# Second graph stage: logits out of the products that turn the state, and the second normalisation on ScalarE

**Profiler page.** How to read it: one execution, slowest core, us unless ns; L and a number is a source line. 1 busy time by engine, 2 the same in 40 slices (tenths; PEclk the granted TensorE clock), 3 DMA queues, 4 the chain that set the end, 5 groups by cost and what they waited for, 6 DMA issues and landing times. The chain is left out here.

```text
span 6146.8 us, 107920 instructions
## 1 busy us (share of the span) xinstructions
PE 5497.9 (89%) x31674; PEld 3582.1 (58%) x31674; DVE 4964.1 (81%) x9353; ACT 3352.9 (55%) x6537; POOL 1704.9 (28%) x3544
## 2 busy tenths in 40 slices
PE   9998999999899917999999994876758999999999
PEld 6666777777788815666666663543434444444444
DVE  8995444444699978999999996986858999999998
ACT  6664444444455505666666662221217878788787
POOL 3331000000254414566656662267350000000000
PEclk9999999999999969999999996997979999999999
DMA  4441000000355521222222221256352222221221
GB/s 137 136 136 54 0 0 0 0 0 0 110 177 176 174 91 62 74 72 72 73 76 72 72 72 35 86 183 234 117 190 88 68 84 82 69 84 66 88 84 48
DMA packets 359539, 528.54 MB, mean 86 GB/s; under 512 B 28000, under 2 KB 298080, under 8 KB 359424
## 3 DMA queue, kind: packets, MB, share of 16 engines
q1 hardware_dynamic: 323120, 401.16, 20.1%
q0 software_dynamic: 36304, 126.13, 6.0%
HBM read 298.06 MB, written 229.13 MB: 86 GB/s over the span
## 5 line engine op out<-in xcount | busy, mean ns | idle before, releaser
L1766 PE MATMUL t_fetched<-t_wpart,t_onehot 128*128 128x512 f32 x4096 | 1221.8, 420 | 35.9 <-DVE t_tout L1871 16.0
L1871 DVE SCALAR_TENSOR_TENSOR t_tout<-t_fetched,t_top,t_tout 128x1024 f32<-128x1024 f32 x896 | 1149.0, 1282 | 36.3 <-PE t_fetched L1766 5.1
L1766 PEld LDWEIGHTS t_fetched<-t_wpart,t_onehot 128*128 128x128 f32 x4096 | 691.7, 188 | 269.2 <-DVE t_tout L1871 131.2
L2704 DVE SCALAR_TENSOR_TENSOR f_line<-f_hinge,f_vec,f_line 128x1024 f32<-128x1024 f32 x512 | 655.0, 1279 | 79.4 <-ACT f_hinge L2582 48.0
L2194 PE MATMUL ts_fetched<-t_wpart,ts_onehot 128*128 128x512 f32 x1608 | 506.6, 449 | 166.0 <-ACT ts_onehot L2169 60.8
L604 PE MATMUL l_ps<-l_wih,l_x 128*64 128x128 f32 (+1 forms) x6144 | 544.6, 312 | 1.0 <-DVE l_ps L530 1.0
L572 ACT ACTIVATE l_act<-l_ps 128x128 f32<-128x128 f32 x1024 | 253.6, 276 | 526.0 <-PE l_ps L604 526.0
L2194 PEld LDWEIGHTS ts_fetched<-t_wpart,ts_onehot 128*128 128x128 f32 x1608 | 304.0, 207 | 317.3 <-DVE ts_tout L2262 187.4
L604 PE MATMUL l_ps<-l_whh,l_ht 128*64 128x128 f32 (+1 forms) x6144 | 488.2, 308 | 0.0
L2621 PE MATMUL f_psc<-f_x,f_wc 128*128 128x512 f32 x1024 | 483.1, 594 | 0.0
L2634 PE MATMUL f_pso<-f_fused,f_wd 128*128 128x512 f32 x1024 | 461.9, 594 | 23.1 <-DVE f_ox L2700 23.1
(11 more groups left out here) (388 smaller groups left out, 10761.9 us busy)
## 6 DMA issues: line engine op xcount, KB each, us to landing
t<-t_tout SPq DMA_DIRECT2D x128, 512.0 KB, 2.6
f_t<-t SPq DMA_DIRECT2D x64, 1024.0 KB, 5.3
g_adj<-in_adj SPq DMA_DIRECT2D x128, 256.0 KB, 3.2
g_adjt<-in_adjt SPq DMA_DIRECT2D x128, 256.0 KB, 2.8
t_x<-x_normalised SPq DMA_DIRECT2D x130, 128.0 KB, 2.4
g_x<-in_x SPq DMA_DIRECT2D x64, 256.0 KB, 2.8
x_kept<-g_x SPq DMA_DIRECT2D x64, 256.0 KB, 2.2
g_x<-x_kept SPq DMA_DIRECT2D x64, 256.0 KB, 2.8
```

The lines of the kernel that those rows point to most:

```text
L1766: mm = pe.matmul(fetched[c % RING][:, h * CH:(h + 1) * CH], one_hot[g][:, c % GRP * P:(c % GRP + 1) * P], w_part[part][:, k, h * CH:(h + 1 ...
L1871: dve.scalar_tensor_tensor(t_out[j][:, :], column[:, :], value, t_out[j][:, :], ALU.add, ALU.max)\
L2704: dve.scalar_tensor_tensor(acc[:, :], source, column(u, "bend", k), acc[:, :], ALU.mult, ALU.add)\
```

**Starting point.**

- median of 3 runs: 6146.52 us (6146.45 to 6148.37)
- profiled execution, time: 6148.58 us
- profiled execution, span: 6146.8 us
- TensorE busy, share of the span: 5497.9 us, 89%
- VectorE busy: 4964.1 us, 81%
- ScalarE busy: 3352.9 us, 55%
- GpSimd busy: 1704.9 us, 28%

**Computes.**

```python
# lstm_out: the states h, made by the stage before
logits = jnp.einsum('bth,lh->btl', lstm_out, W_lin) + b_lin
g = jax.lax.stop_gradient(jnp.argmax(logits, axis=-1).astype(lstm_out.dtype))[..., None]
w = g * lstm_out
inc = jnp.cumsum(w, axis=1)
prefix = inc - w
suffix = inc[:, -1:, :] - inc
return 2.0 * lstm_out + prefix * fw_att + suffix * bw_att
...
def _L1_gnn_ref(x, adj, W, b):
    adj = adj + jnp.eye(n, dtype=adj.dtype)[None, :, :]
    deg = adj.sum(axis=-1)
    deg_inv_sqrt = deg ** (-0.5)
    deg_inv_sqrt = jnp.where(jnp.isinf(deg_inv_sqrt), 0.0, deg_inv_sqrt)
    adj_norm = deg_inv_sqrt[:, :, None] * adj * deg_inv_sqrt[:, None, :]
    h = jnp.einsum('bnf,fo->bno', x, W)
    out = jnp.einsum('bnm,bmo->bno', adj_norm, h)
    return out + b
...
x = x + _L0_ffn_ref(_layernorm(x, axis=-1), ...)       # x2 in the kernel
x = x + _L1_gnn_ref(_layernorm(x, axis=-1), adj, ...)  # x3 in the kernel
x = x + _L1_ffn_ref(_layernorm(x, axis=-1), ...)       # xn3 is its normalised input
```

**Patch.** The logits are no longer computed by products of their own into a PSUM tile of their own. The state is now turned by ordinary matrix products against the identity with two columns of W_lin beside it, 130 columns in all, one product for each tile of nodes and half of the features; the two halves' partial logits are scaled by 2 with the state on their way out of PSUM and added up on VectorE with twice the bias in two small instructions, behind ScalarE's copy. xn3 is no longer written by VectorE as (x3 - mean) * rstd3 but by ScalarE, at the head of its round, as x3 * rstd3 + shift3; GpSimd makes shift3 = (-mean) * rstd3 with two further instructions in front of those for dinv. Two constant loads are added.

```diff
             return sems[-1]
 
         w = sb("g1_w", [P, KD, D])
-        w_lin = sb("g1_wlin", [P, KD, 2])
-        b_lin = sb("g1_blin", [P, NT, 2])
+        turn_lin = sb("g1_turnlin", [P, KD, P + 2])
+        b_lin, two_b = sb("g1_blin", [P, NT, 2]), sb("g1_twob", [P, NT, 2])
         ones_sq = sb("g1_ones_sq", [P, P])
         before = sb("g1_before", [P, P])
         after = sb("g1_after", [P, P])
...
         x3t_out = [sb(f"g1_x3t{j}", [P, KD, N]) for j in range(2)]
         xn3t_out = [sb(f"g1_xn3t{j}", [P, KD, N]) for j in range(2)]
         h_t = sb("g1_ht", [P, KD, N])
-        h2 = sb("g1_h2", [P, NT, D])
-        logit = sb("g1_logit", [P, NT, 2])
+        h2 = sb("g1_h2", [P, NT, KD, P + 2])
+        half_logit, logit = sb("g1_halflogit", [P, NT, 2]), sb("g1_logit", [P, NT, 2])
         picked = sb("g1_picked", [P, NT])
         whf = [sb(f"g1_whf{j}", [P, NT, D]) for j in range(2)]
         whb = [sb(f"g1_whb{j}", [P, NT, D]) for j in range(2)]
...
         pause = sb("g1_pause", [1, 2])
         half = sb("g1_half", [P, NT])
         eps = sb("g1_eps", [P, NT])
-        one = sb("g1_one", [P, NT])
+        one, minus_one = sb("g1_one", [P, NT]), sb("g1_minusone", [P, NT])
+        minus_mean3, shift3 = sb("g1_minusmean3", [P, NT]), sb("g1_shift3", [P, NT])
         row_sum = sb("g1_row_sum", [P, NT])
         is_zero = sb("g1_is_zero", [P, NT])
         deg_safe = sb("g1_deg_safe", [P, NT])
         keep = sb("g1_keep", [P, NT])
         power = sb("g1_power", [P, NT])
         dinv = [sb(f"g1_dinv{j}", [P, NT]) for j in range(2)]
-        ps_logit = ps("g1_ps_logit", [P, NT, 2])
-        ps_h = ps("g1_ps_h", [P, NT, D])
+        ps_h = ps("g1_ps_h", [P, NT, KD, 2 * P])
         ps_y = ps("g1_ps_y", [P, NT, D])
         ps_t = ps("g1_ps_t", [P, KD, N])
         ps_w = ps("g1_ps_w", [P, NT, D])
...
             sem("g1_" + n) for n in ("row_sum_ready", "is_zero_ready", "deg_ready", "keep_ready", "dinv_ready"))
         x3_ready, stats3_ready, mv3_ready, vare3_ready, rstd3_ready, xn3_ready = (
             sem("g1_" + n) for n in ("x3_ready", "stats3_ready", "mv3_ready", "vare3_ready", "rstd3_ready", "xn3_ready"))
+        shift3_ready = sem("g1_shift3_ready")
         x3t_done, x3t_ready, xn3t_done, xn3t_ready = (
             sem("g1_" + n) for n in ("x3t_done", "x3t_ready", "xn3t_done", "xn3t_ready"))
-        CONST_DMAS = 11
+        CONST_DMAS = 13
         LAST = 4
 
         block = ctx.enter_context(nc.Block())
...
 
         @block.sync
         def _(sp):
-            sp.dma_start(w_lin[:, :, :], a["w_lin_t"].rearrange("(k p) c -> p k c", p=P)).then_inc(const_in, 16)
+            sp.dma_start(turn_lin[:, :, P:P + 2], a["w_lin_t"].rearrange("(k p) c -> p k c", p=P)).then_inc(const_in, 16)
+            for k in range(KD):
+                sp.dma_start(turn_lin[:, k, 0:P], a["ident"]).then_inc(const_in, 16)
             sp.dma_start(ident[:, :], a["ident"]).then_inc(const_in, 16)
             for t in range(NT):
                 sp.dma_start(b_lin[:, t, :], a["b_lin"].to_broadcast([P, 2])).then_inc(const_in, 16)
...
             pool.memset(half[:, :], -0.5).then_inc(consts_set, 1)
             pool.memset(eps[:, :], LN_EPS).then_inc(consts_set, 1)
             pool.memset(one[:, :], 1.0).then_inc(consts_set, 1)
-            pool.wait_ge(consts_set, 3)
+            pool.memset(minus_one[:, :], -1.0).then_inc(consts_set, 1)
+            pool.wait_ge(consts_set, 4)
             pool.wait_ge(const_in, 16 * CONST_DMAS)
 
             def body(graph, live):
...
                     n, i, j = graph(3)
 
                     pool.wait_ge(mv3_ready, n + 1)
+                    wait_past(pool, xn3_ready, n)
+                    pool.tensor_tensor(minus_mean3[:, :], mv3[:, :, 0], minus_one[:, :], ALU.mult)
                     pool.tensor_tensor(vare3[:, :], mv3[:, :, 1], eps[:, :], ALU.add).then_inc(vare3_ready, 1)
                     pool.wait_ge(vare3_ready, n + 1)
                     pool.tensor_tensor(rstd3[:, :], vare3[:, :], half[:, :], ALU.pow).then_inc(rstd3_ready, 1)
+                    pool.wait_ge(rstd3_ready, n + 1)
+                    pool.tensor_tensor(shift3[:, :], minus_mean3[:, :], rstd3[:, :], ALU.mult).then_inc(shift3_ready, 1)
                 if live(2):
                     n, i, j = graph(2)
 
...
             def body(graph, live):
                 if live(4):
                     n, i, j = graph(4)
+
+                    act.wait_ge(shift3_ready, n + 1)
+                    wait_past(act, x3t_stored[j], 48 * i)
+                    for t in range(NT):
+                        last = act.activation(xn3_out[j][:, t, :], x3[:, t, :], ACT.Identity, scale=rstd3[:, t:t + 1],
+                                              bias=shift3[:, t:t + 1])
+                    last.then_inc(xn3_ready, 1)
 
                     act.wait_ge(x3t_done, n + 1)
                     wait_past(act, x3t_stored[j], 48 * i)
...
                     act.wait_ge(h_done, n + 1)
                     wait_past(act, wh_ready, n)
                     wait_past(act, s_ready, n)
-                    act.activation(h2[:, :, :], ps_h[:, :, :], ACT.Copy, scale=2.0).then_inc(h2_ready, 1)
+                    act.activation(h2[:, :, :, :], ps_h[:, :, :, 0:P + 2], ACT.Copy, scale=2.0).then_inc(h2_ready, 1)
                 if live(-1):
                     turned_h(graph(-1)[0])
                 if live(2):
...
 
                     pe.wait_ge(h_t_ready, n + 1)
                     wait_past(pe, h2_ready, n)
-                    wait_past(pe, logit_ready, n)
                     for t in range(NT):
                         for k in range(KD):
-                            pe.matmul(ps_logit[:, t, :], h_t[:, k, t * P:(t + 1) * P], w_lin[:, k, :],
-                                      start=(k == 0), stop=(k == KD - 1))
-                    turn(ps_h, h_t).then_inc(h_done, 1)
+                            last = pe.matmul(ps_h[:, t, k, 0:P + 2], h_t[:, k, t * P:(t + 1) * P], turn_lin[:, k, :],
+                                             start=True, stop=True)
+                    last.then_inc(h_done, 1)
                 if live(3):
                     n, i, j = graph(3)
 
...
         def _(dve):
             dve.memset(ones_sq[:, :], 1.0).then_inc(ones_set, 1)
             dve.wait_ge(const_in, 16 * CONST_DMAS)
+            dve.tensor_scalar(two_b[:, :, :], b_lin[:, :, :], 2.0, None, ALU.mult)
             dve.tensor_scalar(fw[:, :], fw[:, :], 0.5, None, ALU.mult)
             dve.tensor_scalar(bw[:, :], bw[:, :], 0.5, None, ALU.mult).then_inc(halves_ready, 1)
             dve.wait_ge(halves_ready, 1)
...
 
                     wait_past(dve, x3_ready, n - 1)
                     dve.tensor_tensor(x2b[j][:, :, :], x2[:, :, :], b_all[:, :, :], ALU.add).then_inc(x2b_ready, 1)
-                if live(4):
-                    n, i, j = graph(4)
-
-                    dve.wait_ge(rstd3_ready, n + 1)
-                    wait_past(dve, x3t_stored[j], 48 * i)
-                    normalised(n, xn3_out[j], x3, mv3, rstd3, xn3_ready)
                 if live(2):
                     n, i, j = graph(2)
 
...
                 if live(0):
                     n, i, j = graph(0)
 
-                    dve.wait_ge(h_done, n + 1)
-                    dve.tensor_tensor(logit[:, :, :], ps_logit[:, :, :], b_lin[:, :, :], ALU.add).then_inc(logit_ready, 1)
+                    dve.wait_ge(h2_ready, n + 1)
+                    dve.tensor_tensor(half_logit[:, :, :], h2[:, :, 0, P:P + 2], two_b[:, :, :], ALU.add)\
+                       .then_inc(half_logit_ready, 1)
+                    dve.wait_ge(half_logit_ready, n + 1)
+                    dve.tensor_tensor(logit[:, :, :], h2[:, :, 1, P:P + 2], half_logit[:, :, :], ALU.add).then_inc(logit_ready, 1)
                     dve.wait_ge(logit_ready, n + 1)
                     dve.tensor_tensor(picked[:, :], logit[:, :, 1], logit[:, :, 0], ALU.is_gt).then_inc(picked_ready, 1)
                     dve.wait_ge(picked_ready, n + 1)
-                    dve.wait_ge(h2_ready, n + 1)
                     wait_past(dve, y_done, n - 1)
                     for wh, att in ((whf, fw), (whb, bw)):
                         for t in range(NT):
-                            last = dve.scalar_tensor_tensor(wh[j][:, t, :], h2[:, t, :], picked[:, t:t + 1], att[:, :],
+                            last = dve.scalar_tensor_tensor(wh[j][:, t, :].rearrange("p (k u) -> p k u", k=KD), h2[:, t, :, 0:P],
+                                                            picked[:, t:t + 1], att[:, :].rearrange("p (k u) -> p k u", k=KD),
                                                             ALU.mult, ALU.mult)
                     last.then_inc(wh_ready, 1)
                 if live(3):
...
 
                     dve.wait_ge(x1_loaded[j], 16 * i + 16)
                     wait_past(dve, x2_ready, n - 1)
-                    dve.tensor_tensor(s[j][:, :, :], x1_in[j][:, :, :], h2[:, :, :], ALU.add).then_inc(s_ready, 1)
```

(6 more changed lines are left out.)

**After the run.** Change in run time: +0.71%.

| | before | after |
|---|---|---|
| median | 6146.49 us (4 runs, 6145.89 to 6148.37) | 6191.31 us (4 runs, 6186.57 to 6192.73) |
| ratio after / before | | 1.0071, 95% interval 1.0056 to 1.0086 |
| span of the profiled execution | 6146.8 us | 6190.9 us |

The kernel became slower by 0.7%. The stage, from its first instruction to the first of the next stage, took 607.0 us before (1577.4 to 2184.4 us) and 652.0 us after (1581.3 to 2233.3 us), 45.0 us more. The rest of the program, whose code is the same, began the stage 3.9 us later and took 4.8 us less behind it, which makes the 44.1 us by which the two profiled spans differ. The forward weighted states (whf) are written by VectorE once a round; from the first to the last of their instructions it took 557.5 us before (1592.0 to 2149.5 us) and 596.3 us after (1596.6 to 2192.9 us). The rounds therefore account for 38.8 of the 45.0 us.

The account below looks back on a forecast made before the run. The prediction took a loop between GpSimd and VectorE as a limit as tight as TensorE and VectorE; its growth, 0.6 us less perhaps 0.05, times 64 rounds made 35 us, so 6181 us, range 6163 to 6195.

Parts of the forecast that it names:

- The 0.73 us taken from VectorE is worth nothing: VectorE's second normalisation, 0.73 us a round, stood where VectorE would else wait for rstd; off the loop, its removal becomes waiting.
- The 0.63 us taken from TensorE is worth nothing: The change takes 0.63 us of turning from TensorE, busy 199 of 200 us; the GpSimd-VectorE loop is as tight a limit.
- the forecast of a gain: GpSimd's additions hide in its idle time; the round falls by TensorE's 0.63 us, 40 us in all, about 6106 us; faster: 0.12.
- ScalarE has room for xn3: ScalarE, busy for 109 of 200 us, has room for its two new instructions.
- GpSimd's two instructions lengthen the loop by 0.46 us, less 0.05 for a quicker rstd: On GpSimd, minus_mean3 ahead of vare3 adds about 0.19 us, shift3 ahead of the power 0.27; undisturbed rstd saves perhaps 0.05.
- half_logit adds 0.15 to 0.2 us: VectorE's added small instruction for the logits, in the loop between xn and x3's next statistics, adds 0.15 to 0.2 us.
- 0.55 us a round, 64 rounds, 35 us in all: Loop growth of 0.6 us a round, less perhaps 0.05, over 64 rounds of the second graph stage: 35 us.

**Why the prediction held, and which terms were too small.**

The main cause of the loss is GpSimd's two added 128x2 instructions. They stand in a chain that returns to itself once a round. GpSimd waits for the statistics of x3, makes rstd3 and the degree's factors in order, then the next round's rstd; VectorE waits for that rstd, writes xn, and goes through logits, picks, weighted states and x3 to the next statistics. With those two instructions alone added to the kernel before, their results unused, it took 6177.5 us against 6148.0; with those two alone taken from the kernel after it took 6155.3 us against 6191.3. GpSimd was busy for half of the stage and yet had no room inside this chain: 4.06 of its 4.5 us of idle time a round lay in the one wait for the statistics. The wait for rstd is the only one that the lists of waits from 1700 to 2100 us show for VectorE, in the kernels before and after and in the four altered ones.

- *The 0.73 us taken from VectorE is worth nothing, because it filled a wait.* Right, nearly. Before, VectorE waited 0.26 us a round for rstd; with the normalisation on ScalarE and nothing added on GpSimd it waited 0.86 us. Moving the whole normalisation cost 33 us and GpSimd's instructions without the move cost 29.5 us, so the move showed no gain; the profiles put the difference ahead of the stage, which itself took 638.7 us with the move and 639.3 us without. Where the logits were changed and nothing was added on GpSimd, the kernel took 6158.3 us with VectorE's normalisation and 6155.3 us without it: 3 us, where 64 times 0.73 us are 47. The Trainium skill, "Perfetto Trace Analysis", section "Optimizing Scalar/DVE Operations", says that if VectorE is saturated, moving work to ScalarE may make sense. At 188 of 200 us VectorE looked saturated here, but the trace shows the moved work beside a wait, and the runs found hardly any gain.
- *The 0.63 us taken from TensorE is worth nothing.* Right, though TensorE was busy for 199 of 200 us. With the logits alone changed it was busy for 187 of 200 us and the kernel took 6158.3 us, 10 us more than before: the one added small instruction of VectorE stands in the loop, and a round is longer by 0.20 us. The 0.63 us itself was too large: TensorE's busy time fell from 8.89 us a round to 8.52, by about 0.4 us, because the eight products that stay took longer, some 275 ns each with 130 columns against some 241 ns with two, 0.27 us in all. The sum for the time did not use it; the forecast of a gain that was weighed against it did.
- *ScalarE has room for xn3.* Right, as far as time goes: with its two instructions kept and GpSimd's two taken out the kernel took 6155.3 us. The trace of the kernel after blames ScalarE's hs for TensorE's largest wait, 1.1 to 1.3 us a round. With ScalarE's work unchanged and GpSimd's two instructions added, the weight loads already waited 0.76 us a round for hs, up from 0.26, as hs waits for GpSimd's dinv. VectorE never had to wait for the aggregation that follows, so this path did not set the round.
- *GpSimd's two instructions lengthen the loop by 0.46 us, less 0.05 for a quicker rstd.* The size is right, in part by luck. From the start on the statistics to xn it took 4.00 or 4.03 us before and 4.33 or 4.65 us after, by turns, 0.47 more in the mean; rstd did take 0.69 instead of 0.74 us, and that gain is inside the 0.47. The parts differ from those in the sum. The kernel's loop holds two rounds; the rounds written out ahead of the loop grew by 0.37 us here, and in the loop every second round has a gap of 0.24 us between GpSimd's instructions, which a longer wait had covered before (last section).
- *half_logit adds 0.15 to 0.2 us.* Right for the instruction: 5.11 us from xn to the next statistics against 4.91. But every second round took 5.19 us, 0.24 more in the mean. This further 0.08 us stands in all three kernels in which GpSimd waits for xn3 as well before it starts on the statistics, and in none of the three others; no run changed that wait alone.
- *0.55 us a round, 64 rounds, 35 us in all.* This is the step that was too small, by two errors that partly cancel. In the rounds written out, where the loop does not turn, the terms fit: 8.88 us before and 9.45 after, 0.57 more. In the loop a round grew by 0.47 + 0.24 = 0.71 us. The first eight intervals, from the first graph's weighted states to the ninth's, while the pipeline fills, took about as long in all as before (66.3 against 66.0 us), and the other 55 grew by 0.70 us each, which makes 38.8 us. One round written out ahead of the loop, in the kernel before:

```profile
1635.04 0.20 POOL L851 TENSOR_TENSOR g_vare<-g_mv,g_eps 128x2 f32<-128x2 f32 x1 [4.06 <-DVE g_mv L1011]
...
1639.01 1.00 DVE L1016 TENSOR_SCALAR g_xn<-g_x,g_mv,g_rstd 128x256 f32<-128x256 f32 x2 [0.26 <-POOL g_rstd L840]
...
1643.92 0.19 POOL L851 TENSOR_TENSOR g_vare<-g_mv,g_eps 128x2 f32<-128x2 f32 x1 [4.07 <-DVE g_mv L1011]
```

The same round in the kernel after:

```profile
1638.10 0.20 POOL L856 TENSOR_TENSOR g_minusmean<-g_mv,g_minusone 128x2 f32<-128x2 f32 x1 [4.26 <-DVE g_mv L1026]
...
1642.44 1.00 DVE L1031 TENSOR_SCALAR g_xn<-g_x,g_mv,g_rstd 128x256 f32<-128x256 f32 x2 [1.28 <-POOL g_rstd L844]
...
1647.55 0.19 POOL L856 TENSOR_TENSOR g_minusmean<-g_mv,g_minusone 128x2 f32<-128x2 f32 x1 [4.26 <-DVE g_mv L1026]
```

- *What was left out.* The stage took 45.0 us more, 6.2 of them outside the rounds. From the stage's first instruction to the first weighted states it took 15.3 us after (1581.3 to 1596.6) and 14.6 us before (1577.4 to 1592.0), 0.6 to 0.7 us more; all three kernels with the two further constant loads took 15.3 us here, and the others 14.4 to 14.6. From the last weighted states to the next stage, while the pipeline empties, it took 40.4 us after (2192.9 to 2233.3) and 34.9 us before (2149.5 to 2184.4), 5.5 us more. With the normalisation alone changed this stretch grew by 3.9 us, with the logits alone by 1.1; what makes it up was not taken apart. Ahead of the stage, where the code is the same, the six profiles differ by up to 3.9 us, with no order that follows the parts of the change.

The predicted 6181 us is 10 us short of the measured 6191.3: 4 us are the rounds, the rest is the start and above all the end of the stage.

**What to carry to other kernels.**

In a software pipeline with fixed instruction orders, look for the chain that returns to its own start once a round: follow it across engines, and see that each piece starts when the one before it ends, with no idle time between. Such a chain sets the pace, however busy or idle its engines are. Here, work taken from an engine that waits in that chain turned into waiting, and work added to an idle engine inside it cost its full length. An engine at 99% need not be the bound: find the chain before moving work to level the busy shares. What a shorter chain would gain in this kernel is not shown, as TensorE was busy for 8.89 of the 8.93 us of a round. And when the sum is made, count the small gaps that a wait still covers: once the wait is gone, they are paid.

**What the runs showed of the hardware that was not expected.**

A 128x2 addition or subtraction on GpSimd takes 0.19 us when nothing overlaps it, but 0.46 to 0.71 us when VectorE runs an addition with both inputs in SBUF, and it then ends 0.05 to 0.06 us behind VectorE's. In the timeline of the kernel after, vare3 (L857, 0.71 us) ends at 1802.37 us and VectorE's addition into s (L1100) at 1802.31; GpSimd's keep, a factor of the degree (L868, 0.60 us), ends at 1804.62 and VectorE's x2b (L1047) at 1804.56. While VectorE's L1042, with one input in PSUM, ran, GpSimd's rstd3 (L859) took 0.70 us; the next rstd (L844), with VectorE waiting, took 0.69.

```profile
1801.62 0.69 DVE L1100 TENSOR_TENSOR g_s<-g_x,g_h 128x512 f32<-128x512 f32 x1
...
1801.66 0.71 POOL L857 TENSOR_TENSOR g_vare<-g_mv,g_eps 128x2 f32<-128x2 f32 x1
...
1802.23 0.68 DVE L1042 TENSOR_TENSOR g_x<-g_ps_y,g_s 128x512 f32<-128x512 f32 x1
...
1802.44 0.70 POOL L859 TENSOR_TENSOR g_rstd<-g_vare,g_half 128x2 f32<-128x2 f32 x1
...
1803.90 0.66 DVE L1047 TENSOR_TENSOR g_x2b<-g_x,g_b 128x512 f32<-128x512 f32 x1
...
1804.02 0.60 POOL L868 TENSOR_TENSOR g_keep<-g_one,g_is_zero 128x2 f32<-128x2 f32 x1
...
1805.12 0.69 POOL L844 TENSOR_TENSOR g_rstd<-g_vare,g_half 128x2 f32<-128x2 f32 x1
```

In the timeline of the kernel before, the same VectorE addition into x2b (L1032 there) held another GpSimd instruction, the vare of the next round, which ended at 1807.74 us, 0.06 us behind it:

```profile
1807.02 0.66 DVE L1032 TENSOR_TENSOR g_x2b<-g_x,g_b 128x512 f32<-128x512 f32 x1
...
1807.19 0.55 POOL L838 TENSOR_TENSOR g_vare<-g_mv,g_eps 128x2 f32<-128x2 f32 x1
```

So the hold moved along the chain with the added instructions and was paid again, by keep instead of vare. In the same way VectorE's addition into s held rstd3 before, which then took 1.09 to 1.16 us, and vare3 after. The Trainium skill, "SBUF — State Buffer", section "Who interferes with whom", states that a VectorE instruction with two SBUF inputs contends with a GpSimd instruction that reads SBUF, and that the order of issue decides which of the two blocks. The trace agrees: in the three cases shown VectorE's addition started 0.04 to 0.17 us ahead of GpSimd's instruction, and the latter ended 0.06 us behind it.

GpSimd has a gap of 0.23 to 0.24 us ahead of vare in every second round, before and after; the kernel's loop holds two rounds, so it falls once in a pass of the loop. The rounds written out ahead of and behind the loop do not have it: after the change, vare started 0.15 us behind dinv's start there (1641.29 and 1641.44 us), and 0.43 us behind it in the loop's round with the gap (1814.17 and 1814.60 us). Before, vare then waited for VectorE's addition in any case, and the gap cost next to nothing; after, every second round is longer, by 0.32 us on the way to xn. That the gap is the loop's turn is read from its place; no run took the loop away.
